# Windowed attention layers: q projected two tiles ahead, and all copies of turned weights on ScalarE

## The edit

In each engine's `attend`, q is projected, squared, normalised and rotated two tiles ahead in place of one, and k's rotated sum is made in the tile before. The sums of the exponentials move from the next tile into the same one, the projection of k stands ahead of the turning of the weights, and ScalarE makes all four copies of turned weights (two partition ranges, two halves). The semaphore of the projections is split into one for q and k and one for v, and the clearing of old semaphores has a block of its own.

```diff
--- before.py
+++ after.py
@@ -813,8 +813,8 @@
 
 
     with ExitStack() as ctx:
-        s = semaphores(ctx, nc, "l_", "w_qkv w_tab w_o w_mlp xs tab a_ready square total root qn cosine v_done rotated "
-                       "t_ready t_free s_ready nmax sub exp_done sums rcp normed p_ready low high earlier_even earlier_odd "
+        s = semaphores(ctx, nc, "l_", "w_qkv w_tab w_o w_mlp xs tab a_ready v_ready square total root qn cosine v_done rotated "
+                       "t_ready t_free s_ready nmax sub exp_done sums rcp normed p_ready placed earlier_even earlier_odd "
                        "o_ready o_free y_ready added mean centred varied ln_sq rstd xn gate gelu up hidden y log bound summed")
         sb = lambda name, shape, dt=F32: ctx.enter_context(nc.sbuf_tensor("l_" + name, shape, dt))
         X, ps = t.X, t.ps
@@ -860,6 +860,12 @@
         ln_square = qn[:, :, :, :].rearrange("p i h d -> p (i h d)")
         ln_rstd = cosine[:, :, :, :].rearrange("p i h d -> p (i h d)")
 
+        with nc.Block() as block:
+            @block.sync
+            def _(e):
+                for signal in t.spent:
+                    e.sem_clear(signal)
+
         with ExitStack() as c0:
             s0 = semaphores(c0, nc, "l0_", "load xT x clear ln_v ln_a")
             ln_vector, ln_scalar = layer_norm(nc, t, t.x[:, :, :], tiles(xn[:, :]), tiles(ln_square), s0, NT)
@@ -868,8 +874,6 @@
                 def _(e):
                     for dst, name in ((base[:, :, :, :], "c_base"), (mask_c[:, :, :], "c_mask_c"), (const[:, :], "c_const")):
                         e.dma_start(dst, a[name]).then_inc(s0.load, 16)
-                    for signal in t.spent:
-                        e.sem_clear(signal)
                     e.wait_ge(s0.load, 48)
 
                 @block.gpsimd
@@ -909,7 +913,7 @@
                 e.sem_inc(s.earlier_odd, START)
 
                 def load_weights(l):
-                    e.wait_ge(s.a_ready, START + l * (6 * NT))
+                    e.wait_ge(s.v_ready, START + l * (2 * NT))
                     e.dma_start(w_qkv[:, :], a["L1_ffn_Wqkv"][l]).then_inc(s.w_qkv, 16)
                     e.wait_ge(s.tab, START + l * 4)
                     for i, name in enumerate(("L1_ffn_q_scale", "L1_ffn_k_scale")):
@@ -991,11 +995,13 @@
                                     rcp[:, :].unsqueeze(2).to_broadcast([P, LH, LD]), ALU.mult).then_inc(s.normed, 1)
 
                 def attend(l):
+                    rotate(l, 1, 0)
                     for T in range(NT):
                         if T + 1 < NT:
-                            for i in range(2):
-                                rotate(l, T + 1, i)
+                            rotate(l, T + 1, 1)
                         normalise_weights(l, T)
+                        if T + 2 < NT:
+                            rotate(l, T + 2, 0)
 
                 begin(0)
                 with e.Fori(0, DEPTH - 1) as l:
@@ -1006,6 +1012,7 @@
             @block.tensor
             def _(e):
                 e.sem_inc(s.a_ready, START)
+                e.sem_inc(s.v_ready, START)
                 e.sem_inc(s.t_ready, START)
                 e.sem_inc(s.o_ready, O_START)
                 e.sem_inc(s.y_ready, START)
@@ -1021,7 +1028,7 @@
                         e.wait_ge(s.v_done, START + n)
                     at = i * INNER + b * CH
                     e.matmul(ps[:, (V_BANK[T] if i == 2 else 0) + b, :], XS[:, T * P:(T + 1) * P], w_qkv[:, at:at + CH],
-                             start=True, stop=True).then_inc(s.a_ready, 1)
+                             start=True, stop=True).then_inc(s.v_ready if i == 2 else s.a_ready, 1)
 
                 def turn(l, T, r):
 
@@ -1074,8 +1081,7 @@
                 def values(l, T, f):
 
                     n = l * NT + T
-                    e.wait_ge(s.low, 2 * n + f + 1)
-                    e.wait_ge(s.high, 2 * n + f + 1)
+                    e.wait_ge(s.placed, 2 * n + f + 1)
                     if f == 0:
                         e.wait_ge(earlier[T % 2], START + (l * (NT // 2) + T // 2 + 1) * 32)
                     for k in range(4):
@@ -1118,27 +1124,29 @@
 
                     for T in range(NT):
                         ahead = T + 1 < NT
-                        if ahead:
-                            project(l, T + 1, 0, 0)
+                        if T == 0:
+                            project(l, 1, 0, 0)
+                            project(l, 1, 0, 1)
                         turn(l, T, 0)
-                        if ahead:
-                            project(l, T + 1, 0, 1)
                         turn(l, T, 1)
                         if T >= 2:
                             out_project(l, T - 2)
                         turn(l, T, 2)
                         turn(l, T, 3)
+                        if ahead:
+                            project(l, T + 1, 1, 0)
+                            project(l, T + 1, 1, 1)
                         if T:
                             turn_weights(l, T - 1, 0)
                             turn_weights(l, T - 1, 1)
-                        if ahead:
-                            project(l, T + 1, 1, 0)
-                            project(l, T + 1, 1, 1)
                         scores(l, T, 0)
                         scores(l, T, 1)
                         if T:
                             values(l, T - 1, 0)
                             values(l, T - 1, 1)
+                        if T + 2 < NT:
+                            project(l, T + 2, 0, 0)
+                            project(l, T + 2, 0, 1)
                         if ahead:
                             project(l, T + 1, 2, 0)
                             project(l, T + 1, 2, 1)
@@ -1225,7 +1233,7 @@
 
                 def squares(l, T, i, b):
                     n = (l * NT + T) * 2 + i
-                    e.wait_ge(s.a_ready, START + (l * NT + T) * 6 + 2 * i + b + 1)
+                    e.wait_ge(s.a_ready, START + (l * NT + T) * 4 + 2 * i + b + 1)
                     if b == 0:
                         e.wait_ge(s.total, START + 2 * n)
                     e.activation(square[:, HALF * b:HALF * (b + 1), :].rearrange("p h d -> p (h d)"), ps[:, b, :], ACT.Square)\
@@ -1239,7 +1247,7 @@
                     e.activation(norm[:, 2, :], norm[:, 1, :], ACT.Exp, bias=const[:, 1:2], scale=-0.5).then_inc(s.root, 1)
 
                 def store_values(l, T):
-                    e.wait_ge(s.a_ready, START + (l * NT + T) * 6 + 6)
+                    e.wait_ge(s.v_ready, START + (l * NT + T) * 2 + 2)
                     e.copy(V[:, T % 3, :], flat2(ps[:, V_BANK[T]:V_BANK[T] + 2, :])).then_inc(s.v_done, 1)
 
                 def store_qk(l, T, r):
@@ -1266,12 +1274,15 @@
                     p = weights[:, T % 2, :, :].rearrange("p h d -> p (h d)")
                     e.activation(p, p, ACT.Exp).then_inc(s.exp_done, 1)
 
-                def place_low(l, T, f):
+                def place(l, T, f):
 
                     n = l * NT + T
                     e.wait_ge(s.p_ready, 2 * n + f + 1)
-                    e.copy(wT[0:LD, 16 * f:16 * f + 16, 0, :], ps[0:LD, PT_BANK[f], :].rearrange("p (m q) -> p m q", q=WIN))\
-                        .then_inc(s.low, 1)
+                    for h in range(2):
+                        at = LD * h
+                        mm = e.copy(wT[at:at + LD, 16 * f:16 * f + 16, h, :],
+                                    ps[at:at + LD, PT_BANK[f], :].rearrange("p (m q) -> p m q", q=WIN))
+                    mm.then_inc(s.placed, 1)
 
                 def store_o(l, T, f):
 
@@ -1295,31 +1306,34 @@
                 def attend(l):
                     for T in range(NT):
                         ahead = T + 1 < NT
-                        if ahead:
-                            squares(l, T + 1, 0, 0)
-                        store_qk(l, T, 0)
-                        if ahead:
-                            squares(l, T + 1, 0, 1)
-                        store_qk(l, T, 1)
-                        if ahead:
-                            inverse_norms(l, T + 1, 0)
-                        store_qk(l, T, 2)
-                        store_qk(l, T, 3)
-                        if T:
-                            place_low(l, T - 1, 0)
-                            place_low(l, T - 1, 1)
+                        if T == 0:
+                            squares(l, 1, 0, 0)
+                            squares(l, 1, 0, 1)
+                            inverse_norms(l, 1, 0)
+                        for r in range(4):
+                            store_qk(l, T, r)
                         if ahead:
                             squares(l, T + 1, 1, 0)
                             squares(l, T + 1, 1, 1)
+                        if T:
+                            place(l, T - 1, 0)
+                        if ahead:
                             inverse_norms(l, T + 1, 1)
+                        if T:
+                            place(l, T - 1, 1)
                         if T:
```

(44 more changed lines are left out.)

## What the kernel has to compute

```python
def attn_layer(x, Wqkv, qs, ksc, Wo):        # HEADS = 16, DIM_HEAD = 64, WINDOW = 32
    q, k, v = jnp.split(x @ Wqkv, 3, -1)      # each split into heads
    q = l2norm(q) * qs
    k = l2norm(k) * ksc
    q = q * cos * scale + rotate_half(q) * sin * scale
    k = k * cos * inv + rotate_half(k) * sin * inv
    out = local_attention(q, k, v)            # softmax over own and earlier window, then times v
    return out.transpose(0, 2, 1, 3).reshape(b, n, INNER) @ Wo

def ffn_layer(x, g, bln, W1, b1, W2, b2):
    ...
    a, gate = jnp.split(xn @ W1 + b1, 2, -1)
    return a * gelu(gate) @ W2 + b2
```

## Where the time went without the edit

| what | value |
|---|---|
| time, median of 3 runs (lowest to highest) | 3716.92 us (3702.21 to 3720.24) |
| the profiled execution: own time, span in the trace | 3709.67 us, 3707.6 us |
| busy over the span: TensorE matmul | 2984.7 us (81%) |
| VectorE | 2847.8 us (77%) |
| ScalarE | 2071.5 us (56%) |
| GpSimd | 1071.0 us (29%) |

### One profiled run, no edit

The page is one execution under the profiler, slowest core; times in us unless marked ns, Lnnn a source line. Parts: engine busy times, 40 slices in busy tenths (PEclk is TensorE's granted clock), DMA queues, the critical chain, the costliest instruction groups (busy, mean ns, idle before and its releaser), DMA issues. The chain is left out here.

```text
span 3707.6 us, 73298 instructions
## 1 busy us (share of the span) xinstructions
PE 2984.7 (81%) x28669; PEld 1623.0 (44%) x28669; DVE 2847.8 (77%) x4196; ACT 2071.5 (56%) x3147; POOL 1071.0 (29%) x614
## 2 busy tenths in 40 slices
PE   4999999944369999957887888788878878887888
PEld 1233333313223333325663565466455635654664
DVE  5999999957626778737886887788678868877885
ACT  2577777752213455636664666566556646665664
POOL 0000000000000000035553554455355535544561
PEclk7899999977657898969999999999999999999999
DMA  3000000000120000011111111011111111110110
GB/s 114 29 1 2 2 2 2 1 7 0 64 66 1 2 1 1 1 50 35 34 46 28 30 30 48 25 34 30 36 36 30 45 33 30 30 48 24 36 30 23
DMA packets 57088, 100.96 MB, mean 27 GB/s; under 512 B 20182, under 2 KB 38548, under 8 KB 55316
## 3 DMA queue, kind: packets, MB, share of 16 engines
q1 hardware_dynamic: 56740, 96.18, 8.8%
HBM read 38.22 MB, written 7.34 MB: 12 GB/s over the span
## 5 line engine op out<-in xcount | busy, mean ns | idle before, releaser
L471 DVE TENSOR_REDUCE a_part<-ps 128x1 f32<-128x512 f32 (+3 forms) x1664 | 993.4, 653 | 204.5 <-PE ps L343 190.4
L452 ACT ACTIVATE a_Pb<-ps 128x1024 f32<-128x1024 f32 (+3 forms) x832 | 767.8, 975 | 475.3 <-PE ps L417 472.2
L1023 PE MATMUL ps<-l_w_qkv,l_XS 128*128 128x512 f32 x1152 | 577.5, 624 | 217.5 <-DVE l_weights L1417 158.1
L343 PE MATMUL ps<-a_KS,a_QS 48*128 48x512 bf16 (+3 forms) x1664 | 503.4, 398 | 66.7 <-DMA a_QS<-pieces 30.5
L966 POOL TENSOR_TENSOR l_sine<-l_qn,l_tab 128x512 f32<-128x512 f32 x192 | 341.1, 1777 | 641.9 <-DVE l_qn L1389 641.4
L393 PE MATMUL ps<-a_Pb,V 128*32 128x256 f32 (+2 forms) x6144 | 441.2, 402 | 0.9 <-ACT a_Pb L452 0.9
L1376 DVE TENSOR_REDUCE l_bounded<-l_square 128x8 f32<-128x512 f32 x384 | 254.6, 684 | 217.9 <-ACT l_square L1231 211.9
L1023 PEld LDWEIGHTS ps<-l_w_qkv,l_XS 128*128 128x128 f32 x1152 | 203.7, 197 | 393.4 <-DVE l_weights L1417 170.6
L417 PE MATMUL ps<-a_QS,a_KS 50*128 50x512 bf16 (+3 forms) x1664 | 323.2, 379 | 17.3 <-ACT a_Pb L452 14.9
L1389 DVE TENSOR_TENSOR l_qn<-ps,l_norm 128x512 f32<-128x512 f32 x384 | 246.7, 684 | 86.7 <-ACT l_norm L1239 86.7
L1037 PE MATMUL ps<-ident,l_hat 128*128 128x128 f32 x1536 | 217.8, 276 | 115.2 <-DVE l_hat L1405 115.2
(11 more groups left out here) (182 smaller groups left out, 4554.8 us busy)
## 6 DMA issues: line engine op xcount, KB each, us to landing
l_V_earlier<-l_V SPq DMA_DIRECT2D x96, 384.0 KB, 3.5
l_V_earlier<-l_V SPq DMA_DIRECT2D x96, 128.0 KB, 3.4
l_w_qkv<-in_L_ffn_Wqkv_dram SPq DMA_DIRECT2D x6, 1536.0 KB, 8.1
pieces<-a_piece SPq DMA_DIRECT2D x12, 512.0 KB, 2.6
a_QS<-pieces SPq DMA_DIRECT2D x96, 64.0 KB
a_KS<-pieces SPq DMA_DIRECT2D x24, 192.0 KB
l_w_o<-in_L_ffn_Wo_dram SPq DMA_DIRECT2D x6, 512.0 KB, 4.0
a_cos<-in_c_cos_dram SPq DMA_DIRECT2D x2, 1024.0 KB, 5.4
```

The costliest lines, as they stand in the source:

```text
L343: mm = e.matmul(bank[:, 0:width], QS[rows, c, pair, qt * P:(qt + 1) * P], KS[rows, pair, b * CH:b * CH + width], start=not masked, stop=Tr ...
L452: e.activation(Pb[:, n % 2, 2 * p:2 * p + 2, a:CH], ps[:, 2 * p:2 * p + 2, a:CH], ACT.Exp)\
L471: e.tensor_reduce(part[:, u % 2, column(h, qt), b:b + 1], bank[:, 0:width], AX.X, ALU.max)\
L1023: e.matmul(ps[:, (V_BANK[T] if i == 2 else 0) + b, :], XS[:, T * P:(T + 1) * P], w_qkv[:, at:at + CH], start=True, stop=True).then_inc(s.a ...
```

## Measured

The kernel now needs 4.5% less time.

The kernel takes 3541.98 us with the change (median of 4 runs, 3534.09 to 3562.87) against 3714.53 us before (4 runs, 3702.21 to 3720.24): a ratio of 0.955, interval 0.950 to 0.960. The profiled execution took 3541.68 us, with a span of 3539.6 us, 168.0 us less than before.

The account below looks back on a forecast made before the run. No engine was taken as full; the order and its waits set the time. 3717 us less 153 for the tiles plus 12 at layer ends gave 3576 us, between 3515 and 3650.

Parts of the forecast that it names:

- no engine was full: Mid-layer, a tile recurs every 17.62 us with TensorE busy 14.62 and VectorE 14.51, so the order sets the time.
- both waits of TensorE: Per mid-layer tile, 1.7 us for the subtracted scores and 1.3 us for the rotated k, which should mostly close.
- VectorE's ring: Mid-layer: q normalised, k projected, squared and normalised, scores reduced, q again; some 15.5 us, as for TensorE's row.
- The tile after: Put at 15.9 us with ScalarE's exponentials behind q's squares; 1.7 us less for 15 tiles in 6 layers, 153 us.
- The rest of the layer: At a layer's end four copies line up on ScalarE, the first tile makes one more q: 2 us a layer lost.
- two copies off VectorE: In each tile two copies of 0.69 us leave VectorE, whose 14.5 us become about 13.1; ScalarE's 11.2 become about 12.4.
- The way to end slower: ScalarE's copies and squares delay exponentials, sums and weights until TensorE waits: 18.1 us a tile, 3762 us; slower chance 0.07.

## Afterwards

### Why the prediction was right, and where it was off

The main cause of the gain is the order of the work in the middle of each layer (q projected two tiles ahead, k projected and squared ahead of the turned weights and their copies, k's rotated sum and the sums of the exponentials earlier): it cut TensorE's waits in a tile from 2.97 to 0.81 us, and the tile from 17.61 us to 15.45, with the same 14.6 us of matmuls in it. What sets the tile's time is a ring, a closed chain in which each instruction waits for the last, from one tile's work to the same work of the next; its steps are called links here. The copies moved from VectorE to ScalarE gave nothing: with the whole new order and the high copies left on VectorE the kernel took 3543.3 us against 3542.0, and the tile 15.44 us. The order's gain is made by its parts together. With the turned weights ahead of k's projection and the copies ahead of k's squares again, the tile took 17.14 us; with q only one tile ahead, 16.25 us.

- That no engine was full and waits between engines set the tile: right. TensorE was busy 14.62 us in 17.6 before and 14.63 in 15.45 after. The Trainium skill (Perfetto Trace Analysis, Identifying the Most-Contended Engine) would have the most occupied engine optimised first, and its Optimization Strategy would have one look for the gaps on that engine and for what ends them. This trace agrees with the second: TensorE, the busiest in the tile, got no less work. For the next busiest, VectorE, 1.3 us less work changed nothing: it was busy 96% of the tile with the high copies and 88% without, and the tile was as long.
- That both waits of TensorE, 1.7 us for the subtracted scores and 1.3 us for the rotated k, would mostly close: right. They went to 0.2 us and nothing, and a wait of 0.8 us for the normalised q came in.
- That VectorE's ring runs over k, from the projection over its squares and norm to the scores and q again: not quite. In the trace this branch has slack: after k's norm and the subtraction VectorE still waits 0.7 us for q's squares. The links are k's projection, TensorE's whole row up to the projection of the next q, that q's squares on ScalarE, and VectorE's row from their sum to the normalised q. Without that wait the branch over k would close in about 14.8 us, an estimate from 15.45 less 0.68, so the 15.5 us laid out for it met the measured tile in part by luck.
- The tile after, 15.9 us by the forecast: this is the term that was mis-sized. It measured 15.45 us. The durations laid out had given 15.5; 0.4 us were added for the exponentials, which ScalarE now takes behind q's squares. They lie in no link of the ring: they run from 2409.92 to 2410.97 in the traced tile, and VectorE takes their sum only at 2413.38, behind k's cosines and rotated sum. Over the 72 whole tiles of the six layers the forecast 1.7 us a tile would make 122 us; 150.8 us were measured.
- The rest of the layer: right in sum, by luck in its parts. Three more tiles a layer at 1.7 us, less 2 us given back, made 19 us over six layers. Measured were 24.4 us gained from layer to layer and 6.3 us lost in the last three intervals, 18.1 us. Of what was lost 1.0 us a layer lies in the very last interval (8.57 us before, 9.59 after); with the high copies on VectorE it was 8.57 again, but the stretches between layers took 6.4 us more in all.
- That two copies off VectorE were part of what shortens the tile: wrong, though the sum did not hang on it. VectorE's work fell only from 14.5 to 13.55 us and not to 13.1, as its product of q with the cosines takes 1.87 us after the change and took 1.23 before. VectorE waited 0.7 us for q's squares and 0.8 us for k's norm in each tile after the change, and the 1.3 us of copies fit into these.
- The way to end slower, ScalarE becoming the ring through copies and squares: it did not happen, but it is real. With all four copies on ScalarE in the old order the kernel took 3949.3 us. There they stand ahead of k's squares, and 1.2 us of the 2.9 by which the tile grew are theirs, 1.7 the clock's. In the change k is projected and squared ahead of the turned weights and their copies, and the copies cost nothing; which part of that order makes them harmless is not shown.

So 3576 us was forecast and 3542 measured, 34 us less: some 28 us of it lie in the 72 whole tiles, which gained more than the 1.7 us each of the forecast, and some 7 us in the start, as the forecast counts from 3717 us and the profiled execution before took 3710.

What stays open: how the 1.7 us that went with the turned weights first divide between TensorE's order and ScalarE's, and what k's early sum and the earlier sums of the exponentials are worth inside the whole change; neither was taken back alone.

### What to carry to other kernels

Follow the ring before moving work between engines: on VectorE, busy 88% of the period with the change, 1.3 us more work cost nothing, while the same copies on ScalarE, busy 64% in the order of before, cost 1.2 us a tile because they stood ahead of a link, and 1.7 us more through TensorE's clock. Ask of each instruction in an in-order queue what it holds up behind it; with k's projection and squares put back behind the turned weights and their copies the tile grew by 1.7 us, with the second tile of lead taken back by 0.8. And try parts of such an order together: k's early sum alone made the kernel 1.8% slower, though it belongs to an order that is 4.5% faster.

### What the runs showed of the hardware

A long wait of TensorE can cost more than it lasts. With waits of 1.67 and 1.30 us in each tile (before), or of 1.86 and 0.48 (the weights turned first), the granted clock stayed at 1.00, which is 2.4 GHz. With all copies on ScalarE in the old order TensorE waited 2.9 and 1.3 us in a tile, and with only k's sum moved once, 2.7 us; behind the long wait the clock was mostly 0.50, 1.2 GHz, the projections' six matmuls took 4.5 and 4.3 us and not 2.84, and the tile grew by 1.6 to 1.7 us. The length of the wait does not settle it: in both kernels a few tiles with the same long wait kept the full clock (17.29 us with k's sum moved, where the others took 18.8; 18.84 with the copies, where most took 20.5), and why those did was not tried. In the last layer with k's sum moved, where the wait was 2.48 us, the clock stayed at 1.00 and the tile took 17.03 us. The Trainium skill (TensorE: Matmul & The Clock Gate, What's actually happening) says that the throttled clock is the default and that activity releases it, with the same two levels; these traces agree in that the clock stood at 0.50 or 1.00 only (a value between in a window mixes the two), fell behind TensorE's long waits and was back at 1.00 while it worked on.

VectorE and GpSimd were slower where their instructions with two SBUF operands met. VectorE's product with the cosines (128x1024) took 1.22 us with GpSimd idle, and 1.87 us where it started while GpSimd's division still had 0.8 us to run; GpSimd's first product with the sines (128x512) took 1.27 us beside VectorE's subtraction, which reads PSUM, and 2.26 us where it started while VectorE's cosines still had 1.1 us to run. So the one that started later took longer, by 0.65 and 1.0 us, nearly the rest of the other. Before the change the cosines started first and took 1.23 us, and GpSimd's product 2.22. Beside VectorE's sum of squares, with one SBUF operand, GpSimd's second product kept 1.27 us. After the change none of these lies in the ring. What the two engines share was not tried here.
